# Row maxima turned by one transposition per group, and another order of the first prologue, in a two-layer decoder kernel

### What does this kernel compute?

```python
# layer 0
logits = jnp.einsum('bhqd,bhkd->bhqk', q, k) * scale
logits = logits + _fourier_bias(alpha, beta, t)[None]
logits = jnp.where(causal[None, None], logits, -jnp.inf)
attn = jax.nn.softmax(logits, axis=-1)
out = jnp.einsum('bhqk,bhkd->bhqd', attn, v)
...
# layer 1
att = jnp.einsum('bhqd,bhkd->bhqk', q, k) * SCALE
att = jnp.where(causal[None, None], att, -jnp.inf)
att = jax.nn.softmax(att, axis=-1)
y = jnp.einsum('bhqk,bhkd->bhqd', att, v)
...
# _fourier_bias
angles = omega[:, None] * disp[None, :]
vec = jnp.einsum('hr,rk->hk', alpha, jnp.cos(angles)) + jnp.einsum('hr,rk->hk', beta, jnp.sin(angles))
```

### What does the change do?

The maxima are written to one tile with 32 columns for each query tile, of which four are used, and one transposition of its 100 columns puts the maxima of query tile t on rows 32t to 32t + 3. ScalarE then copies by query tile, for all four heads at once, where it copied by head. The scores T wait for all four copies. In the first prologue ScalarE makes the product with alpha, GpSimd the copy into the query stack, and the DMAs of the bias tables are issued ahead of those of x. `TABLE` has new times for nearly all pieces of phases 1 and 2 (the lines of it shown here are a part), and so another order of the pieces on every engine.

```diff
--- before.py
+++ after.py
@@ -125,170 +125,170 @@
 TABLE = {
-    1: (71.3, {
+    1: (70.45, {
         "tensor": {
-            "tc a0": [-52.669],
-            "qk": [-43.82, -43.747, -41.489, -37.344],
+            "tc a0": [-48.989],
+            "qk": [-43.574, -42.746, -34.965, -31.908],
...
-            "N": [6.477, 33.75, 49.103, 63.25],
-            "PV": [40.841, 52.597, 64.694, 83.173],
-            "O": [45.618, 56.343, 69.861, 85.345],
+            "N": [9.799, 36.629, 55.663, 67.009],
+            "PV": [44.191, 55.711, 67.471, 85.383],
+            "O": [47.654, 62.225, 75.901, 89.206],
...
-            "mr": [15.907, 16.576, 41.541, 41.561, 57.045, 57.957, 70.824, 72.113],
+            "mr": [16.882, 16.902, 38.867, 41.65, 57.173, 57.193, 65.668, 69.146],
...
-    2: (91.43, {
+    2: (91.45, {
...
-            "N": [131.404, 149.584, 183.16, 201.819],
+            "N": [136.753, 160.992, 188.198, 208.669],
...
-            "mr": [138.072, 138.092, 157.106, 157.126, 192.776, 192.914, 206.933, 208.725],
+            "mr": [137.263, 139.255, 160.384, 164.751, 196.024, 196.044, 212.747, 212.767],
...
@@ -637,12 +637,13 @@
 
         ident = sb(ctx, "ident", [P, P])
         future = sb(ctx, "future", [P, SEQ], BF16)
-        mhalf = sb(ctx, "mhalf", [P, TT])
+        nmax = sb(ctx, "nmax", [P, 2, 32 * (TT - 1) + GROUP])
         x_ring = sb(ctx, "x_ring", [P, RING, TT, DIM])
         x_of = lambda b: x_ring[:, b % RING, :, :]
         flat = lambda x: x.rearrange("p t d -> p (t d)")
-        stats_of = [(sb(ctx, f"bn{k}", [P, TT, 6]), sb(ctx, f"ag{k}", [P, TT, 2]), sb(ctx, f"rs{k}", [P, 3, TT]))
+        stats_of = [(sb(ctx, f"bn{k}", [P, TT, 6]), sb(ctx, f"ag{k}", [P, TT, 2]), sb(ctx, f"rs{k}", [P, 4, TT]))
                     for k in range(2)]
+        mhalf = stats_of[0][2][:, 3, :]
         stats = {tag: stats_of[k % 2] for k, tag in enumerate(("a0", "x0", "ex", "a1", "x1", "ff"))}
 
         class Weights:
@@ -682,7 +683,6 @@
                 self.oh = sb(stack, f"oh{layer}", [P, CT, SEQ], F32R)
                 self.ol = sb(stack, f"ol{layer}", [P, CT, SEQ], F32R)
                 self.parts = sb(stack, f"parts{layer}", [P, 2, 2, SEQ], F32R)
-                self.nmax = sb(stack, f"nmax{layer}", [P, 2, GROUP, TT])
                 self.oT = sb(stack, f"oT{layer}", [P, SEQ])
                 self.o = sb(stack, f"o{layer}", [P, TT, DIM])
                 self.rec = sb(stack, f"rec{layer}", [P, TT, GROUP, 1])
@@ -841,7 +841,8 @@
         mark = lambda name: sem("p_" + name)
         trig_in, ctx_in, small_in, four_in, ctx_home = (mark(n) for n in
                                                         ("trig_in", "ctx_in", "small_in", "four_in", "ctx_home"))
-        key_four, q_four, q_fhi, q_copy, q_lo = (mark(n) for n in ("key_four", "q_four", "q_fhi", "q_copy", "q_lo"))
+        key_four, q_part, q_four, q_fhi, q_copy, q_lo = (mark(n) for n in (
+            "key_four", "q_part", "q_four", "q_fhi", "q_copy", "q_lo"))
         ctx_parts, bias_up, kt_up, kt_hi, kt_lo = (mark(n) for n in ("ctx_parts", "bias_up", "kt_up", "kt_hi", "kt_lo"))
         kt_home = [mark(f"kt_home{k}") for k in range(2)]
         low_in, low_parts, low_up, low_hi, low_lo = (mark(n) for n in ("low_in", "low_parts", "low_up", "low_hi", "low_lo"))
@@ -985,16 +986,14 @@
                     e.wait_ge(*max_up[n, g, UNITS - 1])
                     for free in left[piece]:
                         e.wait_ge(*free)
-                    for t in range(TT):
-                        done = e.transpose(bank(bank_of[piece])[0:GROUP, t * P:(t + 1) * P], a.nmax[:, g % 2, :, t],
-                                           ident[:, :])
-                    done.then_inc(nmax_up.sem)
+                    e.transpose(bank(bank_of[piece])[0:32 * (TT - 1) + GROUP, 0:P], nmax[:, g % 2, :],
+                                ident[:, :]).then_inc(nmax_up.sem)
                 elif kind == "T":
                     n, g, u = key
                     a = att[n // BATCH]
                     base = (g % a.sets) * GROUP + u // 5 * 2
-                    if u % 5 == 0:
-                        e.wait_ge(*max_row[n, g, u // 5])
+                    if u == 0:
+                        e.wait_ge(*max_row[n, g, 1])
                     for free in left[piece]:
                         e.wait_ge(*free)
                     for h, j, at in TURNED[u % 5][0]:
@@ -1210,15 +1209,16 @@
                 if kind == "prologue":
                     ph = key[0]
                     if ph == 1:
+                        e.memset(nmax[:, :, :], 0.0)
                         e.wait_ge(q_fhi, 1)
                         e.tensor_tensor(four[:, 2, 0, :], trig[:, 2, :], fhi[:, 2, :].bitcast(F32),
                                         ALU.subtract).then_inc(key_four)
                         for h in range(HEADS + 1):
                             if h < HEADS:
                                 i = h % 2
-                                e.tensor_scalar(four[:, i, 0, :], trig[:, 0, :], ab[:, 0, h:h + 1], None,
-                                                ALU.mult).then_inc(mine.up())
-                                e.wait_ge(*mine.now)
+                                if h >= 2:
+                                    e.wait_ge(q_lo, h - 1)
+                                e.wait_ge(q_part, h + 1)
                                 e.scalar_tensor_tensor(out=four[:, i, 1, :], in0=trig[:, 1, :], scalar=ab[:, 1, h:h + 1],
                                                        in1=four[:, i, 0, :], op0=ALU.mult, op1=ALU.add).then_inc(q_four)
                             if h > 0:
@@ -1335,26 +1335,25 @@
                                            op0=ALU.mult, op1=ALU.subtract).then_inc(qk_lo.sem)
                 elif kind == "S":
                     n, g, u = key
-                    nmax = att[n // BATCH].nmax
                     e.wait_ge(*s_up[key])
                     if u == 0 and group_before(n, g, 2):
                         e.wait_ge(*nmax_up[group_before(n, g, 2)])
                     if n < BATCH:
                         first = u // 5 * 2
                         if u % 5 == 4:
-                            done = e.tensor_reduce(nmax[:, g % 2, first:first + 2, 1],
+                            done = e.tensor_reduce(nmax[:, g % 2, 32 + first:34 + first],
                                                    bank(bank_of[piece]).rearrange("p (h k) -> p h k", h=2), AX.X, ALU.max)
                         else:
                             for h, t, at in SCORES[u % 5]:
-                                done = e.tensor_reduce(nmax[:, g % 2, first + h, t:t + 1],
+                                done = e.tensor_reduce(nmax[:, g % 2, 32 * t + first + h:32 * t + first + h + 1],
                                                        bank(bank_of[piece])[:, at:at + (t + 1) * P], AX.X, ALU.max)
                         done.then_inc(max_up.sem)
                         continue
                     for h, t, at in SCORES[u % 5]:
-                        width = (t + 1) * P
+                        width, to = (t + 1) * P, 32 * t + u // 5 * 2 + h
                         src = bank(bank_of[piece])[:, at:at + width]
                         done = e.tensor_tensor_reduce(src, src, future[:, SEQ - width:SEQ], -1.0, 3e38, ALU.add, ALU.min,
-                                                      nmax[:, g % 2, u // 5 * 2 + h, t:t + 1])
+                                                      nmax[:, g % 2, to:to + 1])
                     done.then_inc(max_up.sem)
                 elif kind == "O":
                     n, g = key
@@ -1565,14 +1564,19 @@
                     if ph == 1:
                         e.wait_ge(trig_in, 32)
                         e.activation(fhi[:, 2, :], trig[:, 2, :], ACT.Copy).then_inc(q_fhi)
+                        e.activation(four[:, 0, 0, :], trig[:, 0, :], ACT.Copy, scale=ab[:, 0, 0:1]).then_inc(q_part)
                         for h in range(HEADS):
                             i = h % 2
+                            if h + 1 < HEADS:
+                                if h:
+                                    e.wait_ge(q_four, h)
+                                e.activation(four[:, 1 - i, 0, :], trig[:, 0, :], ACT.Copy,
+                                             scale=ab[:, 0, h + 1:h + 2]).then_inc(q_part)
                             e.wait_ge(q_four, h + 1)
                             if h >= 2:
                                 e.wait_ge(q_lo, h - 1)
+                                e.wait_ge(q_copy, h - 1)
                             e.activation(fhi[:, i, :], four[:, i, 1, :], ACT.Copy).then_inc(q_fhi)
-                            e.wait_ge(q_fhi, h + 2)
-                            e.activation(att[0].q[0:64, h, :], fhi[0:64, i, :].bitcast(F32), ACT.Copy).then_inc(q_copy)
                             if h == 6:
                                 e.wait_ge(ctx_in, 16)
```

(52 more changed lines are left out.)

### What does the profiler show before the change?

The page is one execution under the profiler, slowest core; times in us unless marked ns, Lnnn a source line. Parts: engine busy times, 40 slices in busy tenths (PEclk is TensorE's granted clock), DMA queues, the critical chain, the costliest instruction groups (busy, mean ns, idle before and its releaser), DMA issues.

```text
span 3660.8 us, 61512 instructions
## 1 busy us (share of the span) xinstructions
PE 3401.6 (93%) x21474; PEld 2561.6 (70%) x21474; DVE 2627.9 (72%) x7168; ACT 2226.4 (61%) x4067; POOL 1008.0 (28%) x1560
## 2 busy tenths in 40 slices
PE   4999999999999948999999999999999876999998
PEld 3677777777777636777777777777777655766664
DVE  5588888888888754667777776777777643788876
ACT  3577767776777632455555555555555643677776
POOL 1144434444444431222222222222222210000000
PEclk8999999999999979999999999999999987999999
DMA  6554445545564221444444444444444421011010
GB/s 190 88 92 90 79 83 102 107 75 87 94 104 79 33 87 31 77 82 92 87 86 92 92 89 93 87 90 93 91 87 84 76 38 75 12 35 35 24 35 23
DMA packets 203410, 283.39 MB, mean 77 GB/s; under 512 B 48929, under 2 KB 131874, under 8 KB 194274
## 3 DMA queue, kind: packets, MB, share of 16 engines
q1 hardware_dynamic: 203106, 279.46, 39.0%
HBM read 179.49 MB, written 96.73 MB: 75 GB/s over the span
## 4 chain that ended last, share of the span: by engine, by line
PE 78%; DMA 6%; DVE 6%; ACT 4%; issue 3%; POOL 2%; SPq 1%; PEld 0%; POOLq 0%; PEldq 0%; ACTq 0%; DVEq 0%
PE ps L827 36%; PE ps L1001 10%; PE ps L975 9%; PE ps L1015 7%; PE ps L1199 5%; DMA k_stack<-qk_scratch 5%; PE ps L950 2%; PE ps L979 2%; PE ps L1075 1%; ACT pt L1677 1%; POOL pt L1877 1%; PE ps L1026 1%; PE ps L989 1%; SPq L2002 1%; PE ps L885 1%
## 5 line engine op out<-in xcount | busy, mean ns | idle before, releaser
L1677 ACT ACTIVATE pt<-ps 128x512 f32<-128x512 f32 x1280 | 723.3, 597 | 272.1 <-PE ps L1001 225.6
L1877 POOL TENSOR_SCALAR_AFFINE_SELECT pt<-pt 128x256 f32<-128x256 f32 x1024 | 389.2, 416 | 897.9 <-ACT pt L1677 897.8
L975 PE MATMUL ps<-k_stack,q_stack 96*128 96x512 f32 (+3 forms) x2048 | 587.8, 347 | 34.2 <-DMA k_stack<-qk_scratch 21.9
L1356 DVE CUSTOM_DVE_ANT_0 ps<-ps,future 128x512 f32<-128x512 f32 (+3 forms) x1024 | 482.3, 515 | 101.0 <-PE ps L975 94.7
L1001 PE MATMUL ps<-q_stack,k_stack 100*128 100x512 f32 (+3 forms) x2048 | 532.2, 342 | 14.7 <-ACT pt L1677 10.3
L975 PEld LDWEIGHTS ps<-k_stack,q_stack 96*128 96x128 f32 x2048 | 385.0, 194 | 118.4 <-DMA k_stack<-qk_scratch 26.6
L1349 DVE TENSOR_REDUCE nmax<-ps 128x1 f32<-128x512 f32 (+2 forms) x768 | 359.8, 505 | 120.4 <-PE ps L979 117.2
L1001 PEld LDWEIGHTS ps<-q_stack,k_stack 100*128 100x128 f32 x2048 | 344.8, 192 | 86.9 <-ACT pt L1677 35.5
L1883 POOL TENSOR_TENSOR rs<-rs,mhalf 128x4 f32<-128x4 f32 x96 | 97.1, 1011 | 1057.6 <-DVE rs L1392 1056.2
L1015 PE MATMUL ps<-pt,v_ones 128*32 128x512 f32 (+3 forms) x4096 | 304.9, 438 | 8.0 <-POOL pt L1877 8.0
L1661 ACT ACTIVATE q_stack<-ps 4x512 fp32r<-4x512 f32 x512 | 260.9, 573 | 54.3 <-PE ps L989 51.7
(11 more groups left out here) (276 smaller groups left out, 7969.9 us busy)
## 6 DMA issues: line engine op xcount, KB each, us to landing
qk_scratch<-parts SPq DMA_DIRECT2D x64, 1024.0 KB, 5.7
q_stack<-qk_scratch SPq DMA_DIRECT2D x384, 128.0 KB, 6.2
k_stack<-qk_scratch SPq DMA_DIRECT2D x384, 128.0 KB, 6.7
gate_of<-gate_scratch SPq DMA_DIRECT2D x128, 256.0 KB, 6.3
x_mid<-x_ring SPq DMA_DIRECT2D x32, 512.0 KB, 4.0
x_ring<-x_mid SPq DMA_DIRECT2D x32, 512.0 KB, 5.0
x_ring<-in_x SPq DMA_DIRECT2D x16, 512.0 KB, 3.9
out_dram<-x_ring SPq DMA_DIRECT2D x16, 512.0 KB, 2.9
```

The lines of the kernel that those rows point to most:

```text
L975: done = e.matmul(bank(bank_of[piece])[:, at:at + width], a.q[0:96, base + h, t * P:(t + 1) * P], a.k[0:96, base + h, 0:width], start=True ...
L1356: done = e.tensor_tensor_reduce(src, src, future[:, SEQ - width:SEQ], -1.0, 3e38, ALU.add, ALU.min, nmax[:, g % 2, u // 5 * 2 + h, t:t + 1])
L1677: e.activation(dst, src, ACT.Exp).then_inc(exp_up.sem)
L1877: done = e.affine_select(out=blk, in_=blk, compare_op=ALU.is_ge, fill=0.0, base=0, pattern=[[0, 2], [1, P]], channel_multiplier=-1)
```

### How fast was the old version?

| | before |
|---|---|
| median of 3 runs | 3661.45 us (3659.2 to 3665.86) |
| profiled execution: its time, its span | 3662.63 us, 3660.8 us |
| busy: TensorE, VectorE, ScalarE, GpSimd | 93%, 72%, 61%, 28% |
| mean granted clock of TensorE | 0.976 |
| transpositions of maxima (L989) | 512 of 128x128 from 128x4, median 272 ns |
| copies of maxima (L1661) | 512, mean 573 ns |
| first maximum of phase 1, last of phase 1 | at 86.1 and 1250.9 us |
| first and last maximum of phase 2 | at 1503.2 and 2985.0 us |
| a head in the first prologue, VectorE | L1219 0.48, L1222 0.75, L1227 0.68 us |
| a head in the first prologue, ScalarE | L1573 0.63, L1575 0.63 us |

### Did it help?

The edit hardly moved the run time (-0.22%).

| | before | after |
|---|---|---|
| median of 20 runs each | 3665.09 us (3658.69 to 3671.14) | 3657.58 us (3650.51 to 3663.95) |
| ratio | 1 | 0.9978 (95% interval 0.9972 to 0.9984) |
| profiled execution: its time, its span | 3662.63 us, 3660.8 us | 3654.83 us, 3652.9 us |
| mean granted clock of TensorE | 0.976 | 0.970 |

The changed kernel is faster by 0.22%, about 8 us where 32 were forecast.

What follows compares the result with a forecast made beforehand. TensorE was taken to set the pace in the middle of the first two phases, a VectorE and ScalarE chain in the first prologue. 3661.5 - 23 - 9 = 3629.5 us; predicted 3630 us, between 3612 and 3649 us.

Steps and rivals of the forecast that it cites:

- 23 us from TensorE's slots: First two phases: fewer transpositions of maxima save 34.6 us of TensorE's queue in 128 groups, of which 23 us counted.
- 9 us from the prologue: First prologue: 8 us from 1.6 us a head instead of 2.2, plus some from fetching tables early; 9 us counted.
- each transposition holds a slot of 0.09 us: TensorE, transpositions of maxima: 0.09 us each, the same at 100 columns; one left of four saves 0.27 us a group.
- two thirds of the saved slots arrive: First two phases: of 34.6 us saved on TensorE, 23 us shorten the kernel, more in the first phase than the second.
- ScalarE still makes four copies at the old cost: Each group: four ScalarE copies of about 0.57 us; first turned scores wait for all four, 1.15 us more a group.
- the new order is a risk which can only cost: First two phases: the new order must keep TensorE fed and hide the longer wait for copies, or it eats the saving.
- The forecast's own worst case: First two phases: new order feeds TensorE worse, 1.5 us more idle per batch, 32 batches, about 3670 us; slower with 0.04.
- The early fetch: First prologue: tables fetched ahead of x, before at 11.48; may give some more beyond 8 us, held back by GpSimd's constants.

### Why was the prediction wrong?

The forecast was 3630 us, made of 23 us from TensorE's slots, with the new order counted as a risk to them, and 9 us from the prologue. The change brought 0.22%, 8 us. The direction was right, and the size was not; even the direction hangs on the new order of the pieces, which the forecast did not count as a gain.

**The main cause: ScalarE's copies of the maxima became slower, because each reads other rows than the one before.** TensorE transposes the row maxima of each group of four heads, ScalarE copies them in four pieces, and TensorE then computes the scores a second time (the scores T) with the maxima subtracted. The single transposition leaves the maxima of the four query tiles on rows 0, 32, 64 and 96 of the bank, and the four copies of a group read them there. In the changed kernel the copies start 0.60 us apart; before, when all read rows 0 to 3, it was 0.48 us. With one line edited so that all four read rows 0 to 3 again (which subtracts the first query tile's maxima from all tiles), and no other instruction changed, they start 0.48 us apart and the kernel takes 3635.32 us, 0.9904 of the kernel before against 0.9978: 27 us. The lines of the page that show it are, first in the changed kernel and then with that one edit:

```profile
L1666 ACT ACTIVATE q_stack<-ps 4x512 fp32r<-4x512 f32 x512 | 300.8, 587 | 65.0 <-PE ps L989 56.8
```

```profile
L1666 ACT ACTIVATE q_stack<-ps 4x512 fp32r<-4x512 f32 x512 | 263.2, 575 | 61.0 <-PE ps L989 57.8
```

The mean of one copy hardly moved (575 against 587 ns), but busy time rose by 37.6 us, since consecutive copies ceased to overlap. The Trainium skill, page "VectorE: DVE Perf Modes", section "Two Vector instructions with no wait between them", describes such a rule for VectorE: an instruction whose input starts in another group of 32 partitions than the last one read from that memory starts only when all earlier ones have finished. The 0.12 us a copy of this case are on ScalarE, and they agree with that rule carried over to it: records of 0.59 us start 0.60 us apart, one behind the other. Whether other rows of the same 32 would cost as much was not tried.

The steps of the prediction, one by one:

- **That each transposition holds a slot of 0.09 us (the time from one start to the next) of TensorE, whatever its width, so that 0.27 us a group leave its queue: right, and a little low.** Four transpositions of 100 columns took 0.35 us, four of 4 columns 0.36. With one in place of four the same next product began 0.03 us after the first start and not 0.36, which is 0.33 us a group or 42 us in all.
- **That two thirds of the saved slots arrive: wrong as the kernel stands.** With the three transpositions put back (wide ones) the changed kernel took 1.0014 of the kernel before against 0.9978, so the slots are worth 13 us of their 42. About as much became waits for the copies: TensorE waited 19.1 us for them with four transpositions and 32.8 us with one (3.4 us in the kernel before). With the copies reading one set of rows the same step holds: from four narrow transpositions (0.9969) to one (0.9904) it was 24 us, the prologue's few included.
- **That ScalarE still makes four copies at the old cost, and that only the wait for all four is new: this is the step that failed.** The copies went from 0.48 to 0.60 us apart, which cost 27 us. The forecast had read the 573 ns of one record and not the distance from start to start. The wait alone, added to the code of before in the new order, moved the ratio from 0.994 to 0.996, and making the copies by query tile moved it to 0.9969; each of the two steps is no larger than the noise, and together, 11 us, they are clear of it.
- **That the new order is a risk which can only cost: wrong, and it hid how bad the new code is.** The new order with the code of before took 0.994 (0.9927 to 0.9954), 22 us less than before, with the sequences of the second phase 1.1 us closer. The forecast's own worst case has a slip too: 1.5 us more idle time in each of 32 sequences is 48 us, which added to its own sum of 3629.5 gives 3677 and not 3670 us. The new code in the old order took 1.0143, 53 us more, with 58.8 us of waits for copies before the scores T. Order and code have to be judged together: from the first transposition of a group to its scores T the old order leaves 4.1 us in the first phase and 2.7 in the second, the new one 5.3 and 3.6 (medians, both with the old code).
- **That the prologue gives 9 us at 1.6 us a head: over-sized.** Done alone it gave 1 us (interval from 5.5 us faster to 0.7 us slower), while the first scores began 4.2 us earlier in its trace. VectorE's combined operation (a product and a sum) took 1.13 us in place of 0.75, so a head took 1.88 us, and 2.1 in the mean with a break in the middle, against 2.2 before. The early fetch gave less than its 6 us too: the first two of these operations took 2.37 us each beside GpSimd's copies of constants. The Trainium skill, page "SBUF — State Buffer", section "Terms", says that VectorE and GpSimd share a pair of ports, and that the loser is blocked. The trace agrees in part: eleven of the 16 operations have a GpSimd copy of 0.61 us beside them and took 1.12 to 1.13 us, the one with no GpSimd instruction beside it took 0.74 us, and the one whose copy began 0.48 us behind it took 0.75 us; but the 0.38 us added is less than the length of the copy. No run took the copies away, so this cause rests on one trace.

Without the step that failed, with the copies reading one set of rows, the kernel took 3635 us, close to the forecast of 3630. That is partly luck: 22 us of it come from the order, which the forecast had not counted as a gain, and they cover the prologue and the two smaller costs of the copies.

In ratios to the kernel before, each time measured beside it, the steps are these:

| kernel | ratio | step, us |
|---|---|---|
| new order, old code | 0.9940 | -22 |
| and T waits for all four copies | 0.9960 | +7 |
| and copies made by query tile | 0.9969 | +3 |
| and one transposition and the new prologue, all copies from rows 0 to 3 | 0.9904 | -24 |
| and copies from rows 0, 32, 64, 96: the changed kernel | 0.9978 | +27 |

A step is the difference of two ratios times 3666 us. Each ratio has an interval of 0.06 to 0.15% to either side, which is 2 to 5 us; the steps of 7 and 3 us are not told from zero one by one, but their sum is.

One more loss lies at the end of the second phase. From the last product of the experts' first layer to the last product of the attention's output the kernel before took 162.3 us and the changed kernel 175.7 us, and behind that point the two took nearly the same time (650.2 and 648.6 us). The copies do not account for it: with all of them reading rows 0 to 3 it was 174.7 us. The granted clock does in part. Over this stretch, part of it at 2.4 GHz and part at 1.2, it was 0.905 in the mean before and 0.806 in the changed kernel. TensorE's idle time grew by 3.5 us there and its busy time by 9.9 us, with no more work. In the nine traces a lower clock goes with a longer stretch: 162.3 us at 0.905, then 167 to 170 us at 0.84 to 0.87 (five kernels), then 175 to 176 us at 0.80 to 0.81 (three). With the prologue alone changed, so with nothing new in this phase, it was 169.8 us at 0.839. The three kernels at the lowest clock are the three that make a single transposition, and over all its runs the changed kernel's mean clock was 0.970 against 0.974 for the kernel before. Whether the transpositions left out lower the clock was not tried.

### What carries over to other kernels?

Look at the distance from start to start of small ScalarE copies, not at the length of a record: a new layout of their source can add 0.12 us to each without changing the record's mean by more than 3%. A transposition that gathers several small results onto rows 32 apart is cheap for TensorE, and its price is paid by the engine that picks them up one set of rows after the other. When a change comes with a new order of work, run the order with the old code and the new code with the old order; here the first was 22 us faster than before and the second 53 us slower, and the two together 8 us faster.

### What did the runs show of the hardware?

- Four copies of 4x512 by ScalarE out of one PSUM bank took 2.01 us when all read rows 0 to 3, and 2.40 us when they read rows 0, 32, 64 and 96. Reading 128 values four times over, or writing four pieces of 128 in place of one of 512, made no difference (0.477 us apart in both).
- Four transpositions of 100 columns in a row held TensorE as long as four of 4 columns (0.35 and 0.36 us to the start of the next product), although the weight load of each had a record of 126 to 128 ns in place of 84.
- VectorE's combined operation on 128x512 took 0.75 us alone and 1.13 us with a GpSimd copy of 64x512 (0.61 us) beside it.
- Nine kernels with nearly the same work at the end of the second phase took 162.3 us for it at a mean granted clock of 0.905 and 174.7 to 176.4 us at 0.80 to 0.81.
